# A two-layer graph network on one core: who waits for gathered rows in scoring, and when gathered batches are announced in the layer-1 pass

### What does this kernel compute?

```python
# layer 0 (4 heads of 64)
key_e = k_rel[edge_type, edge_src]
val_e = v_rel[edge_type, edge_src]
att = (q[edge_dst] * key_e).sum(-1) * rel_pri[edge_type] / jnp.sqrt(jnp.float32(dk))
# softmax of att over the edges of one destination and type, weighted sum of val_e, node update
...
# layer 1 (4 heads of 64)
e = jax.nn.leaky_relu(a_src[src] + a_dst[dst], NEG_SLOPE)
m = jax.ops.segment_max(e, dst, num_segments=n)
ex = jnp.exp(e - m[dst])
denom = jax.ops.segment_sum(ex, dst, num_segments=n)
alpha = ex / denom[dst]
msg = x[src] * alpha[:, :, None]
out = jax.ops.segment_sum(msg, dst, num_segments=n)
```

### What was edited?

In scoring, the wait for a visit's rows (`arrived`, against a value from a table) goes from VectorE to TensorE, which now loads those values and waits before it makes the next visit's places and this visit's product operand. VectorE waits for TensorE alone, and loads the ring places of four visits behind the product of the visit two before them. TensorE increments a semaphore that nobody waits for. In the layer-1 pass the announcement of a batch goes behind the sixth gather of the next batch, from behind the third.

```diff
             def _(pe):
...
-                blk = {}
+                blk, needs = {}, {}
...
                         for t in range(4):
                             blk[t] = pe.snap(regs[t], min_val=0, max_val=NB - 1)
+                        need = nc.values_load_multi_w_load_instructions(v["need_e"][0:1, V:V + 4], engines=[mybir.EngineType.PE], min_val=1, max_val=NG)[1]
+                        needs.update(enumerate(need))
+                    pe.wait_ge(arrived, needs[V % 4])
+                    pe.sem_inc(present, 1)
                     if V + 1 < NV:
                         spread_places(V + 1)
                     pe.wait_ge(hot_done, V + 1)
...
                 seats = [dve.alloc_register(f"eseat{t}") for t in range(4)]
-                seat_of, need_of = {}, {}
+                seat_of = {}
+
+                def next_seats(V):
+                    for t in range(4):
+                        seat_of[t] = dve.snap(seats[t], min_val=0, max_val=SLOTS - 2)
 
                 def pair(V):
                     b = 2 * (V % 2)
-                    if V % 4 == 0:
-                        dve.load(seats, v["seat_e"][0:1, V:V + 4])
-                        needs = nc.values_load_multi_w_load_instructions(v["need_e"][0:1, V:V + 4], engines=[mybir.EngineType.DVE], min_val=1, max_val=NG)[1]
-                        for t in range(4):
-                            seat_of[t] = dve.snap(seats[t], min_val=0, max_val=SLOTS - 2)
-                            need_of[t] = needs[t]
-                    dve.wait_ge(arrived, need_of[V % 4])
                     dve.wait_ge(dst_done, 2 * V + 2)
                     if V >= 2:
                         dve.wait_ge(sc_done, V - 1)
                     tt(prod[:, b:b + 2], rows[:, ds(seat_of[V % 4], 2), 0:D], psD[:, b:b + 2, 0:D], ALU.mult).then_inc(prod_done, 1)
+                    if V % 4 == 2 and V + 2 < NV:
+                        dve.load(seats, v["seat_e"][0:1, V + 2:V + 6])
+                    if V % 4 == 3 and V + 1 < NV:
+                        next_seats(V + 1)
                     if V:
                         reduce_(V - 1)
+                dve.load(seats, v["seat_e"][0:1, 0:4])
+                next_seats(0)
...
                     for k in range(2 * BA):
...
-                        if k == 2 and m:
+                        if k == 5 and m:
                             landed(m - 1)
```

More of the change, by code:

```diff
@@ L1082, in edge_weights @@
         entry_set = sem("sm_entry")
-        arrived, freed = sem("arrived"), sem("freed")
+        arrived, freed, present = sem("arrived"), sem("freed"), sem("present")
         cut_set, cut_ret, away, fixed, st = map(sem, ("fx_cut", "fx_ret", "sm_away", "fx_done", "sm_steps"))
```

### Where does the old version spend its time?

The page is one execution under the profiler, slowest core; times in us unless marked ns, Lnnn a source line. Parts: engine busy times, 40 slices in busy tenths (PEclk is TensorE's granted clock), DMA queues, the critical chain, the costliest instruction groups (busy, mean ns, idle before and its releaser), DMA issues. The chain is left out here.

```text
span 4152.8 us, 55499 instructions
## 1 busy us (share of the span) xinstructions
PE 2580.8 (62%) x10366; PEld 1771.4 (43%) x10367; DVE 2898.8 (70%) x5700; ACT 1695.7 (41%) x4708; POOL 2235.9 (54%) x2169
## 2 busy tenths in 40 slices
PE   0399945666665656630688886775456566666652
PEld 0255523434443434420466664553344444444441
DVE  5544434588888888888688886664466676777767
ACT  2244423343333434333344443443344444455553
POOL 4322246677666666610344444443777777777740
PEclk9999977677777777655799998997677778888876
DMA  6366689988877777720777772112566666667752
GB/s 205 109 257 264 254 298 290 296 269 260 254 245 242 236 228 242 227 87 21 234 230 234 230 233 57 33 34 48 160 181 182 183 188 189 193 198 197 195 153 77
DMA packets 585457, 801.01 MB, mean 193 GB/s; under 512 B 158603, under 2 KB 488327, under 8 KB 578655
## 3 DMA queue, kind: packets, MB, share of 16 engines
q0 software_dynamic: 115984, 412.50, 32.4%
q1 hardware_dynamic: 450060, 368.13, 28.9%
q10 hardware_dynamic: 19196, 18.13, 1.4%
HBM read 521.85 MB, written 277.86 MB: 193 GB/s over the span
## 5 line engine op out<-in xcount | busy, mean ns | idle before, releaser
L1097 POOL DMA_INDIRECT rows<-kv,kvi x784 | 838.3, 1069 | 413.7 <-issue 210.3
L1158 PE MATMUL psD<-qs,hot 128*128 x1760 | 700.7, 539 | 386.2 <-DVE prod L1405 296.2
L2312 POOL DMA_INDIRECT g_rows<-x1t,srci x784 | 751.1, 958 | 319.9 <-issue 223.6
L1158 PEld LDWEIGHTS psD<-qs,hot 128*128 128x128 f32 x1760 | 425.4, 267 | 608.2 <-issue 550.9
L2488 PE MATMUL g_psM<-g_wv,g_hot 128*128 128x264 f32 x1760 | 565.5, 476 | 105.8 <-DVE g_wv L2614 90.2
L1405 DVE TENSOR_TENSOR prod<-rows,psD 128x512 f32<-128x512 f32 x440 | 301.0, 684 | 292.5 <-SPq L1117 114.9
L1788 PE MATMUL psM<-wv,vhot 128*128 128x260 f32 x1760 | 431.1, 394 | 90.8 <-ACT wv L1737 59.0
L2488 PEld LDWEIGHTS g_psM<-g_wv,g_hot 128*128 128x128 f32 x1760 | 387.0, 231 | 197.9 <-issue 116.1
L1264 ACT ACTIVATE off<-psB,npiota 128x256 f32<-128x256 f32 x440 | 206.6, 470 | 600.8 <-PE psB L1145 568.1
L1788 PEld LDWEIGHTS psM<-wv,vhot 128*128 128x128 f32 x1760 | 323.0, 191 | 198.9 <-issue 82.5
L1700 POOL TENSOR_TENSOR wv<-vrows,wgt 128x1024 f32<-128x1024 f32 x110 | 231.6, 2105 | 295.2 <-DVE vhot L1816 205.2
(11 more groups left out here) (466 smaller groups left out, 4757.3 us busy)
## 6 DMA issues: line engine op xcount, KB each, us to landing
vrows<-val_v SPq DMA_DIRECT2D x440, 256.0 KB
val_v<-rows SPq DMA_DIRECT2D x196, 512.0 KB, 4.5
sums_v<-g_run SPq DMA_DIRECT2D x110, 528.0 KB, 3.8
g_drow<-drow_v SPq DMA_DIRECT2D x55, 512.0 KB
rows<-kv,kvi POOLq DMA_INDIRECT x784, 4.7
g_rows<-x1t,srci POOLq DMA_INDIRECT x784
xs<-in_x ACTq DMA_DIRECT2D x12, 896.0 KB, 10.3
g_ndt<-nodeb SPq DMA_DIRECT2D x440, 6.0 KB
```

The lines of the kernel that those rows point to most:

```text
L1097: nc.gpsimd.indirect_dma_start(out=rows[:, g * GS + k], out_offset=None, in_=table, in_offset=bass.IndirectOffsetOnAxis(ap=index[:, n * GS ...
L1158: nc.tensor.matmul(psD[:, 2 * (V % 2) + j, 0:D], hot[:, V % 2, j * P:(j + 1) * P], node[:, ds(blk[V % 4], 1)].rearrange("p o d -> p (o d)" ...
L2312: nc.gpsimd.indirect_dma_start(out=rows[:, K % (2 * RA)], out_offset=None, in_=dr["x1t"], in_offset=bass.IndirectOffsetOnAxis(ap=v["srci"] ...
```

### How fast was the old version?

| what | us |
|---|---|
| median of 3 runs (4149.06 to 4156.35) | 4152.4 |
| the profiled execution's own time | 4154.54 |
| its span | 4152.8 |
| scoring: first gather to last product | 561.5 to 1816.2 |
| GpSimd gathers of scoring (L1097): busy, idle before them | 838.3, 413.7 |
| of that idle time, waiting for SyncE's release (L1125) | 178.5 in 88 places |
| VectorE busy in 1300 to 1500 us | 167.64 of 200 |
| layer-1 pass: first to last gather | 2893.3 to 3943.2 |
| GpSimd gathers of the layer-1 pass (L2312): busy, idle before them | 751.1, 319.9 |
| DMA share in 700 to 900 us, 1300 to 1500 us, 3400 to 3600 us | 0.91, 0.79, 0.69 |

### Faster or slower?

The kernel now needs 3.4% less time.

The changed kernel takes 4009.3 us (median of 4 runs, 4007.4 to 4012.7), against 4152.8 us of the kernel before on the same chip (4 runs, one more than in the table ahead): a ratio of 0.9655, 95% interval 0.9639 to 0.9672, or 143.5 us less.

The account below looks back on a forecast made before the run. GpSimd's row gathers were taken to set the pace in scoring and the layer-1 pass. From 4152 us, 32 us off for scoring and 45 us for layer-1 gave 4075 us, range 4020 to 4135 us.

Parts of the forecast that it names:

- what sets the pace in scoring, and the sign: Scoring: GpSimd's row gathers set the pace, waiting 178.5 us for slots that VectorE's products free; chance of faster 0.85.
- half of the 79 us would come back: Scoring, VectorE: of 79.0 us idle before products at the register loads, about 40 us would be regained.
- the charge for late rows: Scoring: products waiting for rows now also wait for TensorE's pair, up to 1.91 us each; 5 to 10 us charged.
- the "rest": Scoring, VectorE: a product covers only 0.69 us of the moved load; the next reduction waits for what remains.
- The way to a slower kernel: Scoring: TensorE, held by one visit's rows, cannot prepare the next; 186 us at half of 196 gather groups, about 4300 us.
- TensorE's extra load lies in its idle time: Scoring: the load TensorE takes over falls in its idle time, so nothing was charged for it.
- the ring of the layer-1 pass would take back up to 3.6 us of each turn: Layer-1 pass: the ring of six batches gives up 4.4 us of landing waits and may take back up to 3.6 us.
- 45 of 73 us of landing waits: Layer-1 pass: of 73.2 us GpSimd waits for batches to land before announcing them, 45 us counted as gained.
- ten gathers released by a weighing within the ordinary gap: Layer-1 pass: in 10 places VectorE's weighing released a gather with no more than the usual gap, so the ring has little to spare.
- all but the longest: Layer-1 pass: three gathers more, 3.7 us, cover every landing wait except the longest.

### Why the time fell by 144 us where 77 were forecast

**The main cause.** In scoring VectorE works off products, reductions and softmax steps one after the other (956 us of work in a stage of some 1,255 us), and GpSimd's gathers wait for slots that its products set free. Every four visits its instruction queue loaded and unpacked the values for its wait for rows, 1.4 us of work in which the engine stood still unless a long operation was running. The change takes this block off VectorE. With TensorE waiting for the rows, the layer-1 announcement as before, and this block and the load of the ring places both kept ahead of VectorE's product, the kernel took 4151 us, against 4153 before; without the block it took 4084 us. That is 67 of the 144 us (61 to 74 by other ways to take the difference). Putting the remaining load of the places behind a product gave about 17 us more (4067 us), which is not clear of noise, and announcing the layer-1 batches three gathers later gave 59 us by itself (4096 us).

**Right: what sets the pace in scoring, and the sign.** The forecast had the gathers wait for slots that late products set free, and took VectorE's register work ahead of the products, 79.0 us of idle time that no semaphore explained, as the loss. After the change that idle time is zero, and GpSimd's wait for the release of slots fell from 178.5 to 101.6 us, by as much as the stage became shorter (76 us).

**Wrong: half of the 79 us would come back.** This is the term that was mis-sized: 40 us forecast (some 32 with the charge for late rows taken off), but all 79 us of this idle time went, and with the scoring part alone the kernel was 91 us faster. I reasoned with two loads of like size, one removed and one only moved. The queue's own rows show otherwise: a load takes 0.34 us, and the four register instructions and assertions that unpack the wait's values take about 1 us more. In the block seen closely the expensive part was the one that left. The load that stayed has no unpacking with assertions and fits behind a product of 0.69 us; the "rest" that, by the forecast, the next reduction was to wait for does not show: after the change no reduction sits idle on "issue". The opposite case was measured too: with the whole block behind a product on VectorE, each reduction after it waited 1.8 us (196.5 us in 109 places) and the kernel took 4218 us, 60 us more than before. So what mattered most was the length of the block, and the place only for what is short enough.

**Nearly right: 5 to 10 us for the rows that TensorE now waits for.** VectorE's waits for rows and for TensorE together went from 162.7 to 170.6 us. With VectorE's work kept as it was and only the wait moved, they came to 178.8 us, and the time was the same to within 8 us, so the charge is not resolved by the times. The way to a slower kernel, TensorE held by one visit's rows and late with the next, did not happen: that run took 4151 us, and letting TensorE make the next visit's places ahead of the wait in the changed kernel gave 4009 us, no change.

**Right in effect, wrong in reason: TensorE's extra load lies in its idle time.** One block there costs nothing that shows, together with the move of the wait: the kernel with both on TensorE and VectorE's work kept took 4151 us, as before. But a second block there cost 43 us (4052 us). TensorE had room for about one, not for any number; no run has the wait there without a block, so the price of the first one alone is open.

**Wrong: the ring of the layer-1 pass would take back up to 3.6 us of each turn.** The forecast kept 45 of 73 us of landing waits, the time for which GpSimd waited for a batch before it could announce it; 59 to 60 came. This is the second term that was mis-sized. I had read ten gathers released by a weighing within the ordinary gap as a sign of a ring at its limit; for the size of 3.6 us the forecast gave no row. There were 7 such places after, and 9 with the announcement 2.5 us later still, which took 4011 us: no stall at all. The landing waits left are 3.4 us in 11 places; the longest before was 3.3 us, so three gathers of 3.7 us could cover all of them, not all but the longest, as the forecast had it. With the waits gone GpSimd alone sets the pace of the pass. It issues its 784 gathers at 0.95 us and a gap of 0.3 us: the 990 us from first to last gather are 1.26 us for each. (The Trainium skill, "Perfetto Trace Analysis", section "DMA Instruction — SWDGE (GPSIMD)", says that such an instruction's profile interval ends when the descriptors are written, not when the data has moved. The scoring gathers agree: 0.946 us on the engine and a median of 4.7 us to landing.)

**Missed: 8 us in another stage.** The loop that sums the layer-0 messages, with the same instructions, took 506 us instead of 514. The forecast had nothing for it. Nine more register loads on VectorE ahead of it left it at 505 us. All four kernels with the block of values once on VectorE took 514 to 520 us there, and the one with the block twice took 506 us, so it is not the amount of register work. It is not explained.

### What carries over to other kernels?

Idle time on "issue" ahead of an instruction is often a register block: look at the queue's rows for its pieces before pricing it, since unpacking four values for a wait took about 1 us here and their load 0.34 us, and put such a block on an engine that waits anyway, as long as there is room. Hide a block behind an operation only if it is shorter than that operation. Where one engine waits for arrivals and also passes on the release of slots, let the engine that needs the slots wait for them itself: with GpSimd waiting for the products in place of SyncE the kernel took 15 us less (3994 us), most likely because the releases no longer queue behind the rows.

### What was unexpected of the hardware?

A load of four registers took 0.34 us on VectorE's queue (median of 110), but up to 1.35 us; the one seen closely began with a 0.95 us copy and lasted 1.03 us, until that copy had ended. For each of four values the unpacking took 0.19 us and its bounds assertion 0.02 us, beside gaps, so that a block with one such load came to 1.4 us. The same block on TensorE, where each unpacking took 0.15 us, cost nothing that shows once, and 43 us when doubled. The loop that sums the layer-0 messages, with the same instructions in every kernel, took 505 to 507 us in ten kernels and 514 to 520 us in the four that had the block of values once on VectorE in the stage before.
